# Loops over eight heads in place of pairs of chunks, outputs and state products in turn, a projection stream in another order

## The chip, the cores and the metric

The kernel runs on one core of a Trainium2 chip, alone. The metric is the device time of one execution in microseconds (us). The core has five engines that run side by side and meet in semaphores: TensorE (PE; PEld is its weight load), VectorE (DVE), ScalarE (ACT), GpSimd (POOL) and SyncE (SP), which issues most of the DMAs.

## What is computed

A token embedding, one layer of a gated delta-rule attention with three Householder steps per token, and a mixture of experts, for 16 sequences of 256 tokens with 256 channels. Nearly all of the time goes into the attention. It has 8 heads of 128 channels:

```python
q = _short_conv(x @ Wq, conv_q)            # kernel of 4, then SiLU; k and v likewise, three of each
beta = 2.0 * jax.nn.sigmoid(x @ Wb)
g = -jnp.exp(A_log) * jax.nn.softplus(x @ Wa + dt_bias)
def step(S, inp):                          # one token; S is 128 x 128 for each sequence and head
    S = S * jnp.exp(gt)
    for i in range(3):
        kS = jnp.einsum('bhd,bhde->bhe', ki, S)
        S = S + bi * (ki[..., None] * (vi - kS)[:, :, None, :])
    o = jnp.einsum('bhd,bhde->bhe', qt, S)
    return (S, o)
o = o * rsqrt(mean(o * o) + 1e-05) * rms_weight * silu(x @ Wg)
return o @ Wo
```

## The kernel before

Every engine has its program, written out by hand; what it does is done in that order. `embed` (lines 112 to 390) fetches and normalises the tokens. `attention` (392 to 1077) takes the heads one after the other and each head's 256 tokens in 8 chunks of 32: 64 chunks (`IT`), each for all 16 sequences. With three steps per token a chunk has 96 rows (`R`). The three functions behind it project, route, apply the experts and combine.

Within a chunk `it` the recurrence is a triangular system. Its 12 x 12 diagonal blocks are inverted on VectorE (`lanes`, line 888), one chunk ahead, and travel through DRAM (SyncE's `blocks_out`, `inverses_out`, `inverses_in`); three levels of products (L627, L646, with transposes L656 between) put the inverse together. Then come the products with the state (L663), the solution (L674), the outputs (L683) and the state products (L689), a product that sums squares for the RMS norm (L693), and the Gram matrices of the next chunk (L580), from which VectorE builds the next system (`system`, line 849).

Between these, TensorE works off a stream of items for chunk `it + 2` or `it` through two PSUM banks in turn (`pj`, function `item`): seven projections `c` (L567 with `w_h`, 128 x 512 outputs each), the gate projection `g` (L567 with `w_g`), transposes of values and keys `vn` and `kn` (L571, four each), and decay terms `d` and `s` (L559, L561). ScalarE empties each bank (L724 and L725 for `c`, L733 and L737 for the transposes, L710 to L718 for `d` and `s`, L728 for `g`); item k starts once item k - 2 is emptied. The order is in lists: `PRE` stands ahead of the first level, and of `SLOTS` each level has one list between L627 and L646 and one behind L646:

```python
PRE = [("c", 0), ("vn", 0), ("c", 1), ("vn", 1), ("c", 2), ("vn", 2), ("c", 3), ("vn", 3)]
SLOTS = [([("c", 4), ("kn", 0)], [("c", 5), ("kn", 1)]),
         ([("c", 6), ("kn", 2)], [("kn", 3)]),
         ([("d", 0), ("s", 0)], [("g", 0)])]
```

VectorE's order in a chunk: the convolution's halo (L825), `system` (L853 to L883), a decay (L970), `scale_outputs` of the chunk before (L845, L847), the first convolution, and then in each of two levels the masks (L980) that L646 waits for, a convolution (L838), the subtractions (L987) that the transposes wait for, and another convolution; `lanes`; the right-hand side (L999); two convolutions; four state updates (L1009), one behind each group of L689. ScalarE takes the square roots of `root` (L753) in the middle of `PRE`, copies, the SiLUs (L749), the square of the outputs (L810) and the root of the RMS (L816); GpSimd adds to the squares (L1073) what L693 sums. TensorE issues all sixteen outputs of a chunk (L683, four groups g, one `xs` copy L806 each), then the sixteen state products (four groups).

TensorE, ScalarE, VectorE and GpSimd each run this as a loop of 32 passes with two chunks written out (`pairs`, L459 to L463); registers give the chunk's number to waits, to the slice of `xnT` (chunk number modulo 8) and to the columns of `keep` and `start` (which tell a head's first chunk). SyncE's loop runs over the 8 heads with eight chunks written out.

Of the kernel before, what the change touches and what calls it, by code (L numbers as in the profile page):

```python
# [11 lines left out]
P = 128  # L12
# [379 lines left out]
def attention(nc, t, head, ident, o_dram, sem):  # L392

    with ExitStack() as ctx:
# [155 lines left out]
        def _(pe):  # L550
            def item(kind, a, k, n, it, u):
# [10 lines left out]
                elif kind in "cg":  # L562
                    m = n if kind == "c" else it
# [22 lines left out]
            for n in range(2):  # L586
                for k, (kind, a) in enumerate(FIRST):
                    item(kind, a, n * NF + k, n, None, None)
# [5 lines left out]
            def body(it, u):  # L594
# [3 lines left out]
                def stream(items):  # L598
                    for kind, a in items:
                        if kind == "c" and a == 0:  # L600

                            pe.wait_ge(S["w"], ((it + 2) // NC_ + 1) * 16)
                        if kind == "g":
                            pe.wait_ge(S["wg"], (it // NC_ + 1) * 16)
                        item(kind, a, base + k[0], it + 2, it, u)
                        k[0] += 1
# [72 lines left out]
                for g in range(4):  # L679
# [5 lines left out]
                mm.then_inc(S["o"], 1)  # L685
                for g in range(4):
# [8 lines left out]
            pairs(pe, body)  # L695

        @block.scalar
        def _(act):
            k_parity = [0]

            def item(kind, a, k, n, it, u):
# [4 lines left out]
                if kind == "d":  # L706
                    if not (isinstance(n, int) and n == 0):
# [6 lines left out]
                                         bias=t["start"][:, bass.ds(n, 1)])  # L714
# [4 lines left out]
                elif kind == "c":  # L719
                    if a == 0:  # L720
                        act.wait_ge(S["halo"], n + 1)
                        act.wait_ge(S["wc"], 16 if it is None else ((it + 2) // NC_ + 1) * 16)
# [32 lines left out]
            for n in range(2):  # L755
                for k, (kind, a) in enumerate(FIRST):
                    item(kind, a, n * NF + k, n, None, None)
# [5 lines left out]
            def body(it, u):  # L763
# [3 lines left out]
                def stream(items):  # L767
                    for kind, a in items:
                        item(kind, a, base + k[0], it + 2, it, u)
# [4 lines left out]
                stream(PRE[0:4])  # L774
                root(it + 1, 1 - u)
                stream(PRE[4:])
# [41 lines left out]
            pairs(act, body)  # L818

        @block.vector  # L820
        def _(dve):
            def halo(n):
# [4 lines left out]
                                  t["keep"][:, bass.ds(n, 1)], None, ALU.mult).then_inc(S["halo"], 1)  # L827

            def conv(pos, n):
                tile = ORDER[pos]  # L830
                if pos == 0:
                    dve.wait_ge(S["wc"], (n // NC_ + 1) * 16)
# [124 lines left out]
            for pos in range(TT):  # L957
                conv(pos, 0)
            halo(1)
            system(0, 0)  # L960
            for pos in range(TT):
                conv(pos, 1)
            lanes(0)

            def body(it, u):
                halo(it + 2)
# [3 lines left out]
                dve.tensor_scalar(sdec[:, :], sdn[:, u, :], t["keep"][:, bass.ds(it, 1)], None, ALU.mult  # L970
                                  ).then_inc(S["sdec"], 1)
                scale_outputs(it)
                conv(0, it + 2)
                for lev in range(LEVELS - 1):
# [7 lines left out]
                    conv(2 * lev + 1, it + 2)  # L982
# [7 lines left out]
                    conv(2 * lev + 2, it + 2)  # L990
# [12 lines left out]
                conv(5, it + 2)  # L1003
                conv(6, it + 2)
# [9 lines left out]
            pairs(dve, body)  # L1014
# [3 lines left out]
        def _(pool):  # L1018
# [34 lines left out]
            def body(it, u):  # L1053
# [21 lines left out]
            pairs(pool, body)  # L1075
# [511 lines left out]
```

## Time and profile before

| | |
|---|---|
| time, median of 3 runs | 5063.49 us (5063.31 to 5064.97) |
| the profiled execution: its own time | 5063.5 us |
| the profiled execution: span from first to last instruction | 5061.8 us |
| TensorE busy | 4486.2 us (89%) |
| VectorE busy | 3277.1 us (65%) |
| ScalarE busy | 2726.9 us (54%) |
| GpSimd busy | 880.5 us (17%) |
| mean granted TensorE clock, share of full speed | 0.896 |

The profile is of one execution. Busy time of an engine leaves out what only its sequencer does (waits, branches, register work, issuing DMAs). The loop over chunks runs from about 184 to 4449 us. In a row of the timeline stand start, length, engine, line, operation, what is written and read, the count of records, and in brackets the idle time before it with what ended it; a float32 product leaves two records. Lengths of neighbouring products overlap, so the distance of two starts is the time that the first one takes. A row of a group has busy time, mean length of one record and idle time before. A row of a window has its length, the busy time of each engine with its count, and the granted clock: 1.00 is 2.4 GHz, 0.50 is 1.2 GHz, and what lies between is a window with both.

### The profile page before, as it was taken

How to read it: one execution, taken by the hardware profiler on the slowest of the kernel's cores; microseconds unless marked ns; L12 is line 12 of the kernel's file. 1: busy time of each engine (PE TensorE's matmuls, PEld its weight loads, DVE VectorE, ACT ScalarE, POOL GpSimd, SP SyncE). 2: the span in 40 equal slices, each digit the busy share in tenths (PEclk: the TensorE clock that was granted, in tenths of full speed). 3: DMA queues.
4: the chain of work that ended last, by engine and by line, in shares of the span. 5: the costliest groups of instructions: out<-in, count | busy, mean ns of one | idle time of the engine just before them, and what ended most of it. 6: DMA issues, size and time to landing. Idle time of an engine off the chain costs nothing. (4 is left out here: it accounts for less than half of the span.)

```text
span 5061.8 us, 90250 instructions
## 1 busy us (share of the span) xinstructions
PE 4486.2 (89%) x31444; PEld 3554.8 (70%) x31444; DVE 3277.1 (65%) x7389; ACT 2726.9 (54%) x5407; POOL 880.5 (17%) x713
## 2 busy tenths in 40 slices
PE   2799999999999999999999999999999999987994
PEld 1577777777777777777777777777777777775773
DVE  5777777766677767677666777777766677643111
ACT  2655555565566555555656655555665665532220
POOL 3111111111111111111111111111111111112002
PEclk8899888899899989888998998988988889888997
DMA  3000100000001000010001000100000000043222
GB/s 128 7 12 12 19 12 12 12 18 12 12 12 19 14 12 11 12 20 12 10 12 20 13 12 11 18 13 12 11 17 13 12 12 18 12 150 116 91 84 79
DMA packets 496407, 140.03 MB, mean 28 GB/s; under 512 B 419873, under 2 KB 480801, under 8 KB 495361
## 3 DMA queue, kind: packets, MB, share of 16 engines
q1 hardware_dynamic: 484992, 114.09, 11.0%
q0 software_dynamic: 4608, 12.59, 0.8%
q8 instruction: 328, 5.37, 0.4%
q10 hardware_dynamic: 6272, 6.29, 0.4%
q14 instruction: 207, 1.69, 0.1%
HBM read 76.17 MB, written 56.32 MB: 26 GB/s over the span
## 5 line engine op out<-in xcount | busy, mean ns | idle before, releaser
L567 PE MATMUL pj<-xnT,w_h 128*128 (+1 forms) x1848 | 961.2, 646 | 229.4 <-ACT cv L725 224.3
L838 DVE SCALAR_TENSOR_TENSOR cv<-raw,cw,cv 128x512 f32<-128x512 f32 x1386 | 1133.5, 822 | 34.0 <-ACT cv L725 1.4
L724 ACT COPY raw<-pj 128x512 f32<-128x512 f32 x462 | 273.1, 591 | 867.2 <-PE pj L567 820.2
L567 PEld LDWEIGHTS pj<-xnT,w_h 128*128 128x128 f32 x1848 | 329.7, 198 | 532.1 <-ACT cv L725 276.7
L999 DVE SCALAR_TENSOR_TENSOR xs<-tb,sm,xs 96x128 f32<-96x128 f32 x512 | 138.8, 339 | 481.3 <-PE tb L663 480.9
L1027 POOL TENSOR_TENSOR edx<-edx,qmask 96x512 f32<-96x512 f32 x66 | 82.8, 1254 | 1571.4 <-ACT sdn L718 1571.4
L733 ACT ACTIVATE kd<-pj,sm 96x128 f32<-96x128 f32 x1024 | 287.3, 364 | 87.7 <-PE pj L571 87.7
L1039 POOL TENSOR_TENSOR og<-rt,gate 128x512 f32<-128x512 f32 x65 | 105.2, 1618 | 1260.2 <-DVE rt L847 1260.2
L725 ACT ACTIVATE cv<-pj,cw 128x512 f32<-128x512 f32 x462 | 317.0, 686 | 0.0
L737 ACT ACTIVATE xs<-pj,sm 96x128 f32<-96x128 f32 x1024 | 287.1, 366 | 0.0
L567 PE MATMUL pj<-xnT,w_g 128*128 x256 | 214.0, 984 | 81.1 <-ACT sdn L718 81.1
L683 PE MATMUL ta<-up,xs 128*128 128x32 f32 x2048 | 245.0, 280 | 0.0
L683 PEld LDWEIGHTS ta<-up,xs 128*128 128x128 f32 x2048 | 244.2, 199 | 0.0
L571 PEld LDWEIGHTS pj<-ident,vq 128*96 128x96 f32 x1024 | 120.8, 126 | 140.2 <-issue 140.2
L845 DVE RECIPROCAL rt<-rt 128x512 f32<-128x512 f32 x65 | 217.2, 3342 | 0.3 <-ACT rt L816 0.3
L663 PEld LDWEIGHTS tb<-state,kq 128*128 128x128 f32 x1024 | 174.5, 256 | 56.6 <-issue 56.6
L571 PEld LDWEIGHTS pj<-ident,kq 128*96 128x96 f32 x1024 | 123.6, 134 | 122.5 <-issue 122.2
L1073 POOL TENSOR_TENSOR osq<-osq,qsq 128x512 f32<-128x512 f32 x64 | 81.8, 1278 | 701.6 <-ACT osq L810 701.6
L980 DVE TENSOR_TENSOR p<-wa_,lmask 48x384 f32<-48x384 f32 (+1 forms) x128 | 70.0, 547 | 195.4 <-PE wa_ L627 195.4
L749 ACT ACTIVATE kq<-cv 128x512 f32<-128x512 f32 x264 | 193.9, 816 | 2.6 <-DVE cv L838 2.6
L627 PE MATMUL wb_<-zt,up 96*96 96x48 f32 x2048 | 194.9, 248 | 0.0
L627 PE MATMUL wa_<-zt,up 96*96 96x48 f32 x2048 | 189.8, 246 | 0.0
(275 smaller groups left out, 9842.9 us busy)
## 6 DMA issues: line engine op xcount, KB each, us to landing
o_dram<-og SPq DMA_DIRECT2D x64, 256.0 KB, 3.5
o_in<-o_dram SPq DMA_DIRECT2D x64, 256.0 KB, 4.9
zd_dram<-zl SPq DMA_DIRECT2D x65, 144.0 KB, 2.2
ud_dram<-up SPq DMA_DIRECT2D x520, 9.0 KB
zt<-zd_dram SPq DMA_DIRECT2D x520, 9.0 KB
w1s<-in_L_ffn_w SPq DMA_DIRECT2D x8, 1024.0 KB, 6.4
w2s<-in_L_ffn_w SPq DMA_DIRECT2D x8, 1024.0 KB, 9.8
w_h<-in_w_heads SPq DMA_DIRECT2D x9, 896.0 KB, 4.9
```

Of the source, the lines that this page charges most:

```text
L567: mm = pe.matmul(bank, w, src, start=(h2 == 0), stop=(h2 == KD_ - 1))
L571: mm = pe.transpose(bank[0:R, j * HD:(j + 1) * HD], src[:, 4 * a + j, :], ident[:, :])
L627: mm = pe.matmul(GW[g][0:R if lev > 0 else R // 2, j * R // 2:(j + 1) * R // 2], lhs, lo_hi(zt, lev, 0)[:, b], start=True, stop=True)
L663: mm = pe.matmul(KSB[g][:, j * HD:(j + 1) * HD], kq[:, u, b, :], state[:, b, :], start=True, stop=True)
L683: mm = pe.matmul(o_ps[:, b * C:(b + 1) * C], xs[:, b, :], up[:, u, b, R:], start=True, stop=True)
L724: act.copy(raw[:, tile, :, CS - 1:], bank)
L725: ins = act.mul(cv[:, tile, :, :], bank, cw[:, tile, CS - 1:CS])
L733: ins = act.mul(kd[:, b, :], bank[0:R, j * HD:(j + 1) * HD], sm[:, u, 3, b:b + 1])
L737: ins = act.mul(xs[0:R, b, :], bank[0:R, j * HD:(j + 1) * HD], sm[:, u, 4, b:b + 1])
L749: act.activation(dst, cv[:, tile, :, :], ACT.Silu).then_inc(S["silu"], 1)
L838: dve.scalar_tensor_tensor(out=cv[:, tile, :, :], in0=raw[:, tile, :, i:i + C], scalar=cw[:, tile, i:i + 1], in1=cv[:, tile, :, :], op0=AL ...
L845: dve.reciprocal(rt[:, :], rt[:, :]).then_inc(S["rr"], 1)
```

## The change

`pairs` becomes `heads`: a loop of 8 passes over the heads in which all eight chunks are written out, on each of the four engines, with `hint_back_edge=True`. The body is handed h and c beside `it = h * 8 + c`, so that the slice of `xnT`, the columns of `keep` and `start` (now 8 wide) are constants, and waits for a new head's weights (`w`, `wc`, `wg`) stand only in the chunk that needs them. TensorE alternates between outputs and state products. The lists of the stream are dealt anew: two `c` items open `PRE`, which has two `vn` in place of four; transposes follow the first level's L646, `c` 5 and `c` 6 move one place on, `kn` 3 stands ahead of `d`, and `s` behind the last level. ScalarE's `root` comes after three items instead of four.

```diff
-PRE = [("c", 0), ("vn", 0), ("c", 1), ("vn", 1), ("c", 2), ("vn", 2), ("c", 3), ("vn", 3)]
-SLOTS = [([("c", 4), ("kn", 0)], [("c", 5), ("kn", 1)]),
-         ([("c", 6), ("kn", 2)], [("kn", 3)]),
-         ([("d", 0), ("s", 0)], [("g", 0)])]
+PRE = [("c", 0), ("c", 1), ("vn", 0), ("c", 2), ("vn", 1), ("c", 3)]
+SLOTS = [([("c", 4), ("vn", 2)], [("vn", 3), ("kn", 0)]),
+         ([("c", 5), ("kn", 1)], [("kn", 2), ("c", 6)]),
+         ([("kn", 3), ("d", 0)], [("s", 0), ("g", 0)])]
...
-            t["keep"] = sb("keep", [P, IT + 2])
-            t["start"] = sb("start", [P, IT + 2])
+            t["keep"] = sb("keep", [P, NC_])
+            t["start"] = sb("start", [P, NC_])
...
-        def pairs(eng, body):
-
-            with eng.Fori(0, IT // 2) as i:
-                for u in range(2):
-                    body(i * 2 + u, u)
+        def heads(eng, body):
+
+            with nc.Fori(0, H, engines=[eng.engine], hint_back_edge=True) as h:
+                for c in range(NC_):
+                    body(h * NC_ + c, c % 2, h, c)
...
-                        src = t["xnT"][:, h2, bass.ds(m % NC_, 1), :].rearrange("p a c -> p (a c)")
+                        src = t["xnT"][:, h2, m, :]
...
-                        if kind == "c" and a == 0:
+                        if kind == "c" and a == 0 and c == NC_ - 2:
 
-                            pe.wait_ge(S["w"], ((it + 2) // NC_ + 1) * 16)
-                        if kind == "g":
-                            pe.wait_ge(S["wg"], (it // NC_ + 1) * 16)
+                            pe.wait_ge(S["w"], (h + 2) * 16)
+                        if kind == "g" and c == 0:
+                            pe.wait_ge(S["wg"], (h + 1) * 16)
...
-                for g in range(4):
+                def outputs(g):
                     pe.wait_ge(S["xo"], 4 * it + g + 1)
                     for j in range(4):
                         b = 4 * g + j
                         mm = pe.matmul(o_ps[:, b * C:(b + 1) * C], xs[:, b, :], up[:, u, b, R:],
                                        start=True, stop=True)
-                mm.then_inc(S["o"], 1)
-                for g in range(4):
+                    if g == 3:
+                        mm.then_inc(S["o"], 1)
+
+                def updates(g):
                     for j in range(4):
                         b = 4 * g + j
                         mm = pe.matmul(SUB[g][:, j * HD:(j + 1) * HD], kd[:, b, :], xs[0:R, b, :],
                                        start=True, stop=True)
                     mm.then_inc(S["su"], 1)
+
+                outputs(0)
+                outputs(1)
+                updates(0)
+                outputs(2)
+                updates(1)
+                outputs(3)
+                updates(2)
+                updates(3)
...
-                stream(PRE[0:4])
+                stream(PRE[0:3])
                 root(it + 1, 1 - u)
-                stream(PRE[4:])
+                stream(PRE[3:])
...
-                                  t["keep"][:, bass.ds(n, 1)], None, ALU.mult).then_inc(S["halo"], 1)
+                                  t["keep"][:, c:c + 1], None, ALU.mult).then_inc(S["halo"], 1)
```

## Rows read from the trace of the kernel before

**Rows 1.** The page's head and its line of the engines' busy time.
```profile
span 5061.8 us, 90250 instructions
...
PE 4486.2 (89%) x31444; PEld 3554.8 (70%) x31444; DVE 3277.1 (65%) x7389; ACT 2726.9 (54%) x5407; POOL 880.5 (17%) x713
```

**Rows 2.** Records of line L693: min, median, max ns, first and last start.
```profile
L693 PE MATMUL tb<-osq,one_d x128: 591/593/595, 252.9 to 4445.1; 128*128 128x512 f32 x128
```

**Rows 3.** TensorE's timeline, two chunks in the middle of the loop.
```profile
2516.58 1.03 PE L580 MATMUL wa_<-kq 128*96 128x128 f32 x8
...
2523.43 1.98 PE L567 MATMUL pj<-xnT,w_h 128*128 x4 [1.04 <-ACT cv L725]
...
2535.67 0.60 PE L571 MATMUL pj<-ident,kq 128*96 128x128 f32 x4
2536.20 1.55 PE L646 MATMUL wa_<-p,yc 48*96 48x48 f32 x16
...
2539.04 3.64 PE L567 MATMUL pj<-xnT,w_h 128*128 x4
...
2556.40 1.12 PE L559 MATMUL pj<-gtri,suf 32*128 32x512 f32 x2
...
2561.18 1.98 PE L567 MATMUL pj<-xnT,w_g 128*128 x4 [1.96 <-ACT sdn L718]
...
2581.79 1.11 PE L580 MATMUL wa_<-kq 128*96 128x128 f32 x8 [0.30 <-DVE state L1009]
...
2590.79 1.98 PE L567 MATMUL pj<-xnT,w_h 128*128 x4 [2.31 <-ACT cv L725]
...
2650.19 1.04 PE L580 MATMUL wa_<-kq 128*96 128x128 f32 x8
```

**Rows 4.** Busy time of PE, PEld, DVE, ACT, POOL by window, then PEclk.
```profile
2539.00:2543.00 4.00, 4.00 (x11) 1.85 (x10) 2.72 (x4) 0.28 (x1) 0.00 (x0) 0.57 0.09 21
...
2549.20:2556.40 7.20, 7.20 (x86) 7.15 (x84) 5.39 (x16) 4.92 (x13) 0.00 (x0) 1.00 0.01 2
```

**Rows 5.** TensorE's groups within the loop, 184 to 4450 us.
```profile
L567 PE MATMUL pj<-xnT,w_h 128*128 x1792 | 934.6, 646 | 224.1 <-ACT cv L725 224.1
...
L567 PE MATMUL pj<-xnT,w_g 128*128 x256 | 214.0, 984 | 81.1 <-ACT sdn L718 81.1
...
L663 PE MATMUL tb<-state,kq 128*128 128x128 f32 x1024 | 167.7, 333 | 0.0
...
L663 PE MATMUL ta<-state,kq 128*128 128x128 f32 x1024 | 124.8, 275 | 0.0
...
L689 PE MATMUL wa_<-xs,kd 96*128 96x128 f32 x512 | 122.2, 420 | 0.0
L689 PE MATMUL wb_<-xs,kd 96*128 96x128 f32 x512 | 112.8, 396 | 0.0
...
L689 PE MATMUL ta<-xs,kd 96*128 96x128 f32 x512 | 101.8, 360 | 0.0
...
L689 PE MATMUL tb<-xs,kd 96*128 96x128 f32 x512 | 73.3, 289 | 0.0
...
L674 PE MATMUL wa_<-xs,yt 96*96 96x128 f32 x512 | 66.5, 272 | 0.0
```

**Rows 6.** VectorE's waits: us in total, times, longest.
```profile
DVE raw L825 <- issue: 61.1, 31, 2.2
```

**Rows 7.** ScalarE's groups within the loop.
```profile
L724 ACT ACT_TABLE_LOAD x32 | 41.1, 1283 | 195.4 <-PE pj L567 179.9 <-DVE sm L870 8.8 <-DVE sm L867 6.7
```

**Rows 8.** VectorE's timeline in the chunk of rows 3.
```profile
2516.96 0.40 DVE L825 TENSOR_SCALAR raw<-raw,keep 128x336 f32<-128x336 f32 x1
...
2535.07 0.54 DVE L980 TENSOR_TENSOR p<-wa_,lmask 48x384 f32<-48x384 f32 x1
```

**Rows 9.** Square on ScalarE, from the loop's groups; GpSimd's sum, from the page.
```profile
L810 ACT ACTIVATE osq<-ta 128x512 f32<-128x512 f32 x64 | 38.2, 597 | 85.1 <-PE ta L683 85.1
...
L1073 POOL TENSOR_TENSOR osq<-osq,qsq 128x512 f32<-128x512 f32 x64 | 81.8, 1278 | 701.6 <-ACT osq L810 701.6
```

More of the change, by code:

```diff
@@ L550, in _, with item @@
         def _(pe):
-            def item(kind, a, k, n, it, u):
+            def item(kind, a, k, n, it, u, c):
                 bank = pj[:, k_parity[0] % 2, :]
@@ L587, in _ @@
                 for k, (kind, a) in enumerate(FIRST):
-                    item(kind, a, n * NF + k, n, None, None)
+                    item(kind, a, n * NF + k, n, None, None, n - 2)
                 if n == 0:
@@ L592, in _, with body @@
                         pass
-            def body(it, u):
+            def body(it, u, h, c):
                 base = it * NS + N0
@@ L599, in stream @@
                     for kind, a in items:
-                        if kind == "c" and a == 0:
-                            pe.wait_ge(S["w"], ((it + 2) // NC_ + 1) * 16)
-                        if kind == "g":
-                            pe.wait_ge(S["wg"], (it // NC_ + 1) * 16)
-                        item(kind, a, base + k[0], it + 2, it, u)
+                        if kind == "c" and a == 0 and c == NC_ - 2:
+                            pe.wait_ge(S["w"], (h + 2) * 16)
+                        if kind == "g" and c == 0:
+                            pe.wait_ge(S["wg"], (h + 1) * 16)
+                        item(kind, a, base + k[0], it + 2, it, u, c)
                         k[0] += 1
@@ L691, in body @@
                     mm.then_inc(S["su"], 1)
+                outputs(0)
[6 more added lines that the diff above has]
+                updates(3)
                 pe.wait_ge(S["oqs"], it + 1)
                 pe.matmul(rms_ps, t["one_d"][:, :], osq[:, :], start=True, stop=True).then_inc(S["rms"], 1)
-            pairs(pe, body)
+            heads(pe, body)
         @block.scalar
@@ L699, in _, with item @@
             k_parity = [0]
-            def item(kind, a, k, n, it, u):
+            def item(kind, a, k, n, it, u, h, c):
                 bank = pj[:, k_parity[0] % 2, :]
@@ L713, in item @@
                     ins = act.activation(edx[:, :, R:], bank.rearrange("p (b c) -> p b c", b=B), ACT.Exp,
-                                         bias=t["start"][:, bass.ds(n, 1)])
+                                         bias=t["start"][:, (c + 2) % NC_:(c + 2) % NC_ + 1])
                 elif kind == "s":
@@ L721, in item @@
                         act.wait_ge(S["halo"], n + 1)
-                        act.wait_ge(S["wc"], 16 if it is None else ((it + 2) // NC_ + 1) * 16)
+                        if it is None:
+                            act.wait_ge(S["wc"], 16)
+                        elif c == NC_ - 2:
+                            act.wait_ge(S["wc"], (h + 2) * 16)
                     tile = ORDER[a]
@@ L756, in _ @@
                 for k, (kind, a) in enumerate(FIRST):
-                    item(kind, a, n * NF + k, n, None, None)
+                    item(kind, a, n * NF + k, n, None, None, None, n - 2)
                 for pos in range(TT):
@@ L761, in _, with body @@
                     root(0, 0)
-            def body(it, u):
+            def body(it, u, h, c):
                 base = it * NS + N0
@@ L768, in stream @@
                     for kind, a in items:
-                        item(kind, a, base + k[0], it + 2, it, u)
+                        item(kind, a, base + k[0], it + 2, it, u, h, c)
                         k[0] += 1
@@ L816, in body, with halo @@
                 act.activation(rt[:, :], rms_ps, ACT.Sqrt, bias=t["eps_rms"][:, :]).then_inc(S["rt"], 1)
-            pairs(act, body)
+            heads(act, body)
         @block.vector
         def _(dve):
-            def halo(n):
+            def halo(n, c):
                 dve.wait_ge(S["conv"], NCV * n)
@@ L826, in halo, with conv @@
                                   raw[:, :, :, C:].rearrange("p t b w -> p (t b) w"),
-                                  t["keep"][:, bass.ds(n, 1)], None, ALU.mult).then_inc(S["halo"], 1)
-            def conv(pos, n):
+                                  t["keep"][:, c:c + 1], None, ALU.mult).then_inc(S["halo"], 1)
+            def conv(pos, n, h, c):
                 tile = ORDER[pos]
-                if pos == 0:
-                    dve.wait_ge(S["wc"], (n // NC_ + 1) * 16)
+                if pos == 0 and h is None:
+                    dve.wait_ge(S["wc"], 16)
+                elif pos == 0 and c == NC_ - 2:
+                    dve.wait_ge(S["wc"], (h + 2) * 16)
                 dve.wait_ge(S["item_out"], place(n, "c", pos) + 1)
@@ L957, in _, with body @@
             for pos in range(TT):
-                conv(pos, 0)
-            halo(1)
+                conv(pos, 0, None, None)
+            halo(1, 1)
             system(0, 0)
             for pos in range(TT):
-                conv(pos, 1)
+                conv(pos, 1, None, None)
             lanes(0)
-            def body(it, u):
-                halo(it + 2)
+            def body(it, u, h, c):
+                halo(it + 2, (c + 2) % NC_)
                 system(it + 1, 1 - u)
@@ L969, in body @@
                 dve.wait_ge(S["item_out"], it * NS + NF)
-                dve.tensor_scalar(sdec[:, :], sdn[:, u, :], t["keep"][:, bass.ds(it, 1)], None, ALU.mult
+                dve.tensor_scalar(sdec[:, :], sdn[:, u, :], t["keep"][:, c:c + 1], None, ALU.mult
                                   ).then_inc(S["sdec"], 1)
                 scale_outputs(it)
-                conv(0, it + 2)
+                conv(0, it + 2, h, c)
                 for lev in range(LEVELS - 1):
@@ L981, in body @@
                                           ).then_inc(S["p2m"], 1)
-                    conv(2 * lev + 1, it + 2)
+                    conv(2 * lev + 1, it + 2, h, c)
                     for g in range(2):
@@ L989, in body @@
                             ALU.subtract).then_inc(S["zadd"], 1)
-                    conv(2 * lev + 2, it + 2)
+                    conv(2 * lev + 2, it + 2, h, c)
                 lanes(it + 1)
@@ L1002, in body @@
                     ins.then_inc(S["r"], 1)
-                conv(5, it + 2)
-                conv(6, it + 2)
+                conv(5, it + 2, h, c)
+                conv(6, it + 2, h, c)
                 for g in range(4):
@@ L1012, in body @@
                     ins.then_inc(S["state"], 1)
-            pairs(dve, body)
+            heads(dve, body)
             scale_outputs(IT)
@@ L1051, in _, with body @@
             pool.wait_ge(S["gate"], 1)
-            def body(it, u):
+            def body(it, u, h, c):
                 pool.wait_ge(S["item"], it * NS + N0)
@@ L1073, in body @@
                 pool.tensor_tensor(osq[:, :], osq[:, :], qsq[:, :], ALU.add).then_inc(S["oqs"], 1)
-            pairs(pool, body)
+            heads(pool, body)
             pool.wait_ge(S["item_out"], IT * NS + N0)
```

2 lines of the change are left out of this document (1 added, 1 removed).

## Prediction

> **What bounds the kernel now.** I read the page first: the profiled execution spans 5061.8 us (5063.5 as timed, the 1.7 us between lie outside the span), and that is the median of the runs shown, so a sum made against it needs no scaling. TensorE is busy 89% of it [rows 1]. All that the change touches is the loop over the 64 chunks, so I went next to a mark that each chunk leaves once, the product for the RMS sum (L693, two records a chunk): from 252.9 to 4445.1 us are 63 steps of 66.5 us [rows 2]. The loop is some 4260 us of the span; the rest stays as it is.
>
> Then TensorE's timeline of one chunk [rows 3]. The chunk that opens at 2516.58 closes at 2581.79: 65.21 us. The next one opens behind the loop's branch and lasts to 2650.19: 68.40 us. So two things have a price here: what the branch adds, and what lies inside 65 us. Inside, TensorE is almost never idle. It waits 1.04 us ahead of the second c item (for ScalarE to empty the bank), about as much ahead of the two that follow, and 1.96 us ahead of the gate item. The rest is work, but some of it is twice as long as the like of it elsewhere: the c item at 2539.04 takes 3.64 us, the one at 2523.43 takes 1.98. That is the granted clock: 0.57 over 2539 to 2543, that is mostly at the lower of the two levels (1.2 instead of 2.4 GHz), and 1.00 over 2549.2 to 2556.4 [rows 4].
>
> How much the clock costs is read from groups of like products [rows 5]. L674 and L689 are both 96 rows by 128 columns and come equally often. L674's first group takes 66.5 us for 512 records; the four of L689 take 101.8 + 122.2 + 112.8 + 73.3 = 410.1 where 4 x 66.5 = 266 would do: 144 us too much. L689 stands right behind the outputs (L683), 32 short products in a row. The gate item (w_g): 214.0 us where 64 x 1.98 = 127 would do, 87 too much; behind it the first half of L663 takes 167.7 and the second 124.8, 43 too much. The gate comes behind d, s, the short products of the last level and the wait. The c items (w_h): 934.6 where 448 x 1.98 = 887 would do, 48 too much; the dear one above stands behind the first level's L646. In sum 322 us, 5 us of each chunk, are paid for a clock that fell after stretches of short products or idle time.
>
> **The change part by part.**
>
> *Loops.* 32 branches become 8. By the pair above one costs 3.2 us, by the mean 2 x (66.54 - 65.21) = 2.7; I take 2.7, as it rests on all chunks. It has its parts in the rows: VectorE stands 61.1 us over 31 branches (2.0 each) ahead of L825, its first instruction of a pair, with nothing to wait for [rows 6]; and ScalarE loads a table ahead of the first c evacuation in 32 of the 64 chunks, 1.28 us each [rows 7], for which the second c item waits 2.31 instead of 1.04 us [rows 3]. 24 branches less: 65 us. The 8 left are hinted; no row shows what a hint does, so each costs between 0 and 2.7, 22 us in all; I take the middle. Together 76 us, between 65 and 86. Indices and waits that become constants cost nothing on TensorE and ScalarE, which have work queued there; on VectorE, ahead of L825, they would show as idle time in chunks without a branch, and there is none.
>
> *Outputs and state products alternate.* The work stays, the order becomes o0 o1 u0 o2 u1 o3 u2 u3. The longest stretch of outputs alone is halved, and 96 x 128 products stand between. Does the clock hold? The nearest row is 2549.2 to 2556.4: the second level's L646, transposes, the third level's L627, all but the transposes products of 48 columns, and 1.00 all through [rows 4]. So short products broken up by denser ones do not pull it down. Bounds 0 and 144 us; I take 120, nearer that row, for the two outputs at the head still stand together. The price: the last output ends two groups (some 1.8 us) later, and with it Square, GpSimd's sum and L693, which TensorE used to find ready. Square and sum take 0.60 + 1.28 us [rows 9] beside the 1.8 us of u2 and u3, two hand-overs come on top: a wait between 0 and 0.6 us ahead of L693, and I take 0.4. The next term shows that VectorE hides it; uncovered it is 26 us. VectorE takes its state updates as each product lands, four in turn as before.
>
> *Stream dealt anew, ahead of L646.* Two groups of transposes (0.53 us each, from 2535.67 to 2536.20 [rows 3]) leave the stretch ahead of the first L646, and as two c items now open it, one of three waits for a bank goes: TensorE is there 2 us earlier. But L646 needs VectorE's masked product. VectorE runs without a gap from L825 at 2516.96 to L980 at 2535.07, which ends at 2535.61 [rows 8]; L646 starts at 2536.20 [rows 3]. So 0.6 us is all that can be had, and in the new order VectorE is late next: TensorE will stand over 1 us ahead of L646. With the state updates ending 0.2 us later after the last product, 0.35 us of a chunk is left: 22 us, between 0 and 38.
>
> *Behind L646.* The two groups of transposes land here, and nothing hides them: 2 x 0.53 x 64 = 68 us lost. In return no c item stands right behind L646: transposes do, and they lose little at the lower clock. Of the 48 us of the c items I take 40 back (0 to 48).
>
> *Tail.* d now stands behind a group of transposes, s behind the last level. The wait of the gate item stays: from d at 2556.40 to the gate at 2561.18 are 4.8 us of ScalarE's two exponentials and their table, in the old order as in the new. The stretch of thin work is cut in two by the transposes, but its second half with the wait remains. Of 87 + 43 = 130 us I take half, 65 (0 to 130).
>
> Here a rule speaks against the change. At 2549.2 to 2556.4 the transposes between L646 and L627 are all that is dense, and the clock stays at 1.00 [rows 4]. The Trainium skill, TensorE: Matmul & The Clock Gate, Part 4 (PE-mode transpose), says that a transpose does not count as TensorE activity in the way a product does. By that rule the transposes moved behind L646 and ahead of d would hold nothing up; the row speaks against it, and the second rival says what that would cost.
>
> Sum: 76 + 120 + 22 - 68 + 40 + 65 = 255 us. 5063.5 - 255 = 4808 us.
>
> **The rivals.**
>
> *The clock gives nothing at the products and the gate.* Alternating leaves the clock low, now through outputs and products, and the new wait ahead of L646 adds idle time. For it: L689 is dear in all four groups [rows 5], and the gate item at 1.96 us of idle time [rows 3]. Against it: [rows 4]. Then 76 + 22 - 68 + 40 = 70 us are left: 4993 us.
>
> *Transposes hold nothing up.* Tail and c items give nothing, alternation does: 76 + 120 + 22 - 68 = 150, 4913 us.
>
> *The long body.* Each body is four times as long. If VectorE stands at each chunk's start as it now does at each pair's (2.7 us, 64 times for 32: 86 us more instead of 76 less), and the clock gives nothing as in the first rival, the sum is 86 + 68 - 22 - 40 = 92 us slower: 5156. It decides once a chunk loses over 1.1 us with the clock as before, over 4 us with it mended. Against: L825's idle time falls on 31 starts and on none of the chunks in between, so code in a line is not waited for.
>
> *More than that.* Every term at its good end: 86 + 144 + 38 - 68 + 48 + 130 = 378, 4685 us.
>
> **How the numbers follow.** Forecast 0.60 (its own range 4740 to 4880), clock gives nothing 0.18, transposes 0.09, long body 0.06, more 0.07. The range 4700 to 4995 takes in the first three and leaves the last two out. About 0.2% is what a measurement of this kernel can tell from no change. Faster: all but the long body and a little of the first rival, in which 70 us may also be lost by waits not seen: 0.91; within 0.2%: 0.02; slower: 0.07.
>
> **What would show it.** Loops: L825's idle time in 7 chunk starts at most, L724's table load 8 times. Alternation: L689's groups near 66.5 us each for 512. Stream: idle time ahead of the first L646, over 1 us, ended by VectorE's L980; c items near 1.98 us throughout. Tail: the gate group nearer 165 us than 214. A chunk without a branch lasts some 62.5 us. It is wrong if L689 stays at 400 us, if L646 waits much longer than 1.5 us, or if VectorE or ScalarE shows idle time with no releaser inside a body.

## The result, and the profile after

The changed kernel takes 5051.6 us (median of 20 runs) beside 5064.5 us for the kernel before in the same runs: a ratio of 0.9973 [0.9961, 0.9986]. It is faster, by 13 us where 255 were forecast, and the time lies outside the range. It also scatters more: nineteen of its twenty runs lie between 5021 and 5083 us and one at 5103, those of the kernel before within 4 us. The profiled execution took 5026.1 us, 25 under the median, so the tables below flatter the change by about that much.

The page of the changed kernel, its head and busy times, against [rows 1]:

```profile
span 5022.0 us, 89202 instructions
...
PE 4456.5 (89%) x31444; PEld 3539.7 (70%) x31444; DVE 3277.6 (65%) x7389; ACT 2686.2 (53%) x5359; POOL 880.4 (18%) x713
```

TensorE leaves the same 31444 records and is busy for only 30 us less. Its mean granted clock is 0.905 of full speed, before it was 0.896. TensorE's waits (us in total, times, longest):

```profile
PE pj L567 <- ACT cv L739: 105.4, 128, 1.2
PE pj L567 <- ACT edx L724: 104.7, 64, 1.6
PE wa_ L646 <- DVE p L996: 86.0, 64, 1.7
...
PE tb L704 <- POOL osq L1089: 13.4, 52, 0.3
```

The wait for a bank fell from 224.1 us [rows 5] to 105.4. In its place stands the wait that was foreseen: 86.0 us ahead of the first L646, for VectorE's masked product (L980 before, L996 now). The product for the RMS sum (L693 before, L704 now) waits 0.3 us, as foreseen. TensorE's groups within the loop, against [rows 5]:

```profile
L567 PE MATMUL pj<-xnT,w_h 128*128 128x512 f32 x1792 | 882.4, 622 | 105.4 <-ACT cv L739 105.4
...
L567 PE MATMUL pj<-xnT,w_g 128*128 128x512 f32 x256 | 201.8, 935 | 104.7 <-ACT edx L724 104.7
L663 PE MATMUL tb<-state,kq 128*128 128x128 f32 x1024 | 170.0, 337 | 0.0
...
L691 PE MATMUL wb_<-xs,kd 96*128 96x128 f32 x512 | 83.9, 314 | 0.0
L691 PE MATMUL wa_<-xs,kd 96*128 96x128 f32 x512 | 83.4, 313 | 0.0
L691 PE MATMUL tb<-xs,kd 96*128 96x128 f32 x512 | 78.0, 303 | 0.0
L691 PE MATMUL ta<-xs,kd 96*128 96x128 f32 x512 | 72.8, 286 | 0.0
```

The state products (L689 before) now take 318.1 us in sum instead of 410.1, and the c items 882.4 instead of 934.6: 92 and 52 us gained. The tail hardly moved: gate item 201.8 (214.0), first half of L663 170.0 (167.7). What took the gain away are groups that the prediction had no loss at the low clock for: the first L646 itself and what stands behind it. (The groups of L571, L656 and L627 also count the same work at other places of a chunk.) In the same view of the changed kernel:

```profile
L627 PE MATMUL wb_<-zt,up 96*96 96x48 f32 x2048 | 214.8, 263 | 0.0
L627 PE MATMUL wa_<-zt,up 96*96 96x48 f32 x2048 | 209.4, 260 | 0.0
...
L571 PE MATMUL pj<-ident,kq 128*96 128x128 f32 x1024 | 174.6, 299 | 0.0
L571 PE MATMUL pj<-ident,vq 128*96 128x128 f32 x1024 | 173.5, 297 | 7.3 <-ACT cv L739 7.3
L656 PE MATMUL tb<-ident,zt 96*96 96x96 f32 x1024 | 136.4, 290 | 0.0
...
L656 PE MATMUL ta<-ident,zt 96*96 96x96 f32 x1024 | 122.5, 271 | 0.0
L646 PE MATMUL wb_<-p,yc 48*96 48x48 f32 x1024 | 121.8, 280 | 0.0
L646 PE MATMUL wa_<-p,yc 48*96 48x48 f32 x1024 | 107.4, 259 | 86.0 <-DVE p L996 86.0
```

The same view of the kernel before has:

```profile
L627 PE MATMUL wb_<-zt,up 96*96 96x48 f32 x2048 | 194.9, 248 | 0.0
L627 PE MATMUL wa_<-zt,up 96*96 96x48 f32 x2048 | 189.8, 246 | 0.0
L571 PE MATMUL pj<-ident,kq 128*96 128x128 f32 x1024 | 158.5, 279 | 0.0
L571 PE MATMUL pj<-ident,vq 128*96 128x128 f32 x1024 | 153.6, 273 | 0.0
...
L656 PE MATMUL tb<-ident,zt 96*96 96x96 f32 x1024 | 106.5, 247 | 0.0
L656 PE MATMUL ta<-ident,zt 96*96 96x96 f32 x1024 | 105.4, 246 | 0.0
L646 PE MATMUL wa_<-p,yc 48*96 48x48 f32 x1024 | 99.5, 247 | 0.0
L646 PE MATMUL wb_<-p,yc 48*96 48x48 f32 x1024 | 98.2, 246 | 0.0
```

The same products, the same count of records: L656 takes 47 us more, L627 39.5, L571 36, this L646 31.5, together 154. TensorE's timeline of the changed kernel shows where, in one of the dearest chunks:

```profile
2445.74 1.56 PE L646 MATMUL wa_<-p,yc 48*96 48x48 f32 x16 [1.44 <-DVE p L996]
2447.14 2.00 PE L646 MATMUL wb_<-p,yc 48*96 48x48 f32 x16
2449.07 1.09 PE L571 MATMUL pj<-ident,vq 128*96 128x128 f32 x4
...
2450.81 1.49 PE L656 MATMUL tb<-ident,zt 96*96 96x96 f32 x8
...
2453.37 2.69 PE L627 MATMUL wa_<-zt,up 96*96 96x48 f32 x16
...
2458.42 3.55 PE L567 MATMUL pj<-xnT,w_h 128*128 128x512 f32 x4
```

And the windows of that stretch (length, busy time of PE, PEld, DVE, ACT, POOL, then the granted clock):

```profile
2441.88:2445.70 3.82, 2.42 (x10) 1.15 (x8) 3.75 (x5) 1.80 (x5) 3.62 (x3) 1.00 0.26 41
2445.74:2449.07 3.33, 3.33 (x32) 3.24 (x32) 3.04 (x5) 0.35 (x2) 0.84 (x1) 0.84 0.50 54
2449.07:2462.25 13.18, 13.18 (x66) 11.06 (x66) 5.99 (x9) 3.96 (x11) 0.00 (x0) 0.52 0.03 6
2462.25:2471.09 8.84, 8.84 (x90) 7.82 (x89) 6.13 (x19) 6.10 (x15) 0.00 (x0) 1.00 0.01 3
```

TensorE stands still for 1.44 us, does the 16 thin products of L646 (32 records), and within them the clock falls to the lower level (1.2 GHz). It stays there for 13 us, through transposes and L627, and is back behind a c item that takes 3.55 us. In the kernel before, in the chunk of [rows 3], the clock fell behind L646 without a wait, and a c item stood right there: it took 3.64 us [rows 3], the window around it has 0.57, and from 2549.2 on the clock is full [rows 4].

Not every chunk looks like this. From the first L646 to the third level's L627, 17 of 63 chunks take 16.1 to 16.2 us, 16 take 17.8, 15 take 19.3 to 19.4, 3 take 21.1 and 12, that one among them, 22.7; before, 30 took 15.8 and 33 took 17.4 to 17.5. All 17 short ones have the same wait of 1.44 us, and their clock holds (1.00 from 2648.7 to 2665.0 in one of them). In the 15 dearest the c item is dear too; in the 31 between, the clock is back before it, during the transposes of L656 or right behind them (in the chunk below the granted clock is 0.50 up to 2523.1 and 1.00 from there on):

```profile
2515.49 2.13 PE L646 MATMUL wa_<-p,yc 48*96 48x48 f32 x16 [1.44 <-DVE p L996]
...
2521.84 1.43 PE L656 MATMUL tb<-ident,zt 96*96 96x96 f32 x8
2523.11 0.82 PE L656 MATMUL ta<-ident,zt 96*96 96x96 f32 x8
```

By stretches of a chunk (mean of 63 chunks, us; each stretch runs from the start of one product in TensorE's timeline to the start of the next one named, and "chunk" is the sum):

| kernel | L693 to first L646 | to third level's L627 | to L674 | to L683 | to L693 | chunk |
|---|---|---|---|---|---|---|
| before | 22.00 | 16.64 | 15.09 | 3.50 | 9.32 | 66.54 |
| after | 20.28 | 18.80 | 15.07 | 3.50 | 8.12 | 65.78 |

Times 64: the first stretch gained 110 us, the second lost 138, the third gained 1, the last gained 77. That is some 50 us within the loop (48 over the 63 chunks measured); outside them the changed span is 8 us longer, which leaves the 40 us between the two spans.

### The profile page after: what moved, and what is told of

Its sections match the earlier page's. It is cut to its first block and busy times, and to the rows that moved or that the text cites. A ratio compares the mean times of both kernels' runs of the same rounds, so it can differ in the third digit from the quotient of the medians.

```text
span 5022.0 us, 89202 instructions
## 1 busy us (share of the span) xinstructions
PE 4456.5 (89%) x31444; PEld 3539.7 (70%) x31444; DVE 3277.6 (65%) x7389; ACT 2686.2 (53%) x5359; POOL 880.4 (18%) x713
## 3 DMA queue, kind: packets, MB, share of 16 engines
q14 instruction: 197, 1.61, 0.1%
## 5 line engine op out<-in xcount | busy, mean ns | idle before, releaser
L567 PE MATMUL pj<-xnT,w_h 128*128 128x512 f32 x1848 | 909.1, 622 | 110.5 <-ACT cv L739 105.4
L738 ACT COPY raw<-pj 128x512 f32<-128x512 f32 x462 | 273.7, 592 | 868.8 <-PE pj L567 795.5
L567 PE MATMUL pj<-xnT,w_g 128*128 128x512 f32 x256 | 201.8, 935 | 104.7 <-ACT edx L724 104.7
L683 PEld LDWEIGHTS ta<-up,xs 128*128 128x128 f32 x2048 | 254.6, 199 | 0.0
L683 PE MATMUL ta<-up,xs 128*128 128x32 f32 x2048 | 254.5, 274 | 0.0
L663 PEld LDWEIGHTS tb<-state,kq 128*128 128x128 f32 x1024 | 178.4, 260 | 62.2 <-issue 62.2
L627 PE MATMUL wb_<-zt,up 96*96 96x48 f32 x2048 | 214.8, 263 | 0.0
L627 PE MATMUL wa_<-zt,up 96*96 96x48 f32 x2048 | 209.4, 260 | 0.0
L571 PEld LDWEIGHTS pj<-ident,vq 128*96 128x96 f32 x1024 | 123.7, 135 | 118.9 <-issue 69.3
L627 PEld LDWEIGHTS wa_<-zt,up 96*96 96x96 f32 x2048 | 204.5, 180 | 0.0
L627 PEld LDWEIGHTS wb_<-zt,up 96*96 96x96 f32 x2048 | 204.2, 180 | 0.0
```

Of the source, the lines that this page charges most:

```text
L627: mm = pe.matmul(GW[g][0:R if lev > 0 else R // 2, j * R // 2:(j + 1) * R // 2], lhs, lo_hi(zt, lev, 0)[:, b], start=True, stop=True)
L663: mm = pe.matmul(KSB[g][:, j * HD:(j + 1) * HD], kq[:, u, b, :], state[:, b, :], start=True, stop=True)
L683: mm = pe.matmul(o_ps[:, b * C:(b + 1) * C], xs[:, b, :], up[:, u, b, R:], start=True, stop=True)
L738: act.copy(raw[:, tile, :, CS - 1:], bank)
```

## The experiments

Each kernel below ran four times beside the kernel before (5064 to 5066 us in every batch); medians and ratios are of these. Their stretches are those of the table above; L674 to L683 is left out, 3.50 us in all of them. "After" is the changed kernel:

| kernel | us | to first L646 | to third L627 | to L674 | L683 to L693 | chunk |
|---|---|---|---|---|---|---|
| loops alone | 4988.5 | 20.71 | 17.01 | 14.26 | 9.76 | 65.24 |
| alternation alone | 5121.1 | 24.40 | 16.45 | 15.63 | 7.57 | 67.56 |
| alternation, hinted pairs | 5043.6 | 22.38 | 17.13 | 15.58 | 7.57 | 66.16 |
| stream alone | 5158.2 | 21.18 | 19.14 | 15.01 | 9.32 | 68.16 |
| loops and alternation | 4973.1 | 20.85 | 17.23 | 15.68 | 7.57 | 64.83 |
| the same, convolutions later | 4970.1 | 20.88 | 17.32 | 15.73 | 7.57 | 64.99 |
| loops and alternation, L693 doubled | 4880.2 | 21.53 | 16.76 | 14.19 | 7.57 | 63.55 |
| after, c item doubled | 4915.7 | 20.67 | 17.19 | 14.64 | 8.27 | 64.25 |
| after, convolutions later | 4713.8 | 18.60 | 16.38 | 14.57 | 7.61 | 60.67 |
| convolutions later, outputs first | 4789.3 | 18.41 | 16.33 | 14.44 | 9.45 | 62.14 |
| convolutions later, d earlier | 4551.8 | 18.59 | 16.28 | 12.27 | 7.70 | 58.35 |

**The loops alone.** Of the kernel before, only the loop.

```diff
-            with eng.Fori(0, IT // 2) as i:
-                for u in range(2):
-                    body(i * 2 + u, u)
+            with nc.Fori(0, H, engines=[eng.engine], hint_back_edge=True) as h:
+                for c in range(NC_):
+                    body(h * NC_ + c, c % 2, h, c)
```

> Only the loops over heads with eight chunks written out and the hint; outputs before state products and the old stream. Theory A (the redealt stream gives back what loops and alternation bring): the branches' price goes, 32 times 2.7 us as the hint leaves no idle time at L825: about 86 us less, 4978 us. Rival B (the branches' time was hidden, so the loops bring little): 5040 to 5063 us. Rival C (chunks of equal length settle against the granted clock, whatever the order): a spread of tens of us between runs here too.

4988.5 us, ratio 0.9834 [0.9809, 0.9858]: 77 us less, where the term was 76. The stretch that holds the branch gains 83 us in 64 chunks; the three others cancel out (the tail gains 53, the second and last lose 24 and 28), and outside the loop the span is some 7 us longer. What was saved is the number of passes and not the price of each: the first stretch takes 23.56 us at the start of a pass and 20.36 inside one (before: 23.56 and 20.48). VectorE's stand is gone there, but ScalarE's table load is not, and behind the longer wait for it the second c item meets the low clock:

```profile
2285.25 3.57 PE L567 MATMUL pj<-xnT,w_h 128*128 128x512 f32 x4 [2.18 <-ACT cv L728]
```

Inside a pass it waits 0.90 us and takes 1.98.

**Alternation alone**, in the old loop and the old stream.

```diff
+                outputs(0)
+                outputs(1)
+                updates(0)
+                outputs(2)
+                updates(1)
+                outputs(3)
+                updates(2)
+                updates(3)
```

> Only outputs and state products in turn; pairs of chunks and the old stream. Theory A: the clock holds in the state products in most chunks, as in the trace of the changed kernel where outputs and products took 8.12 us instead of 9.32: 1.2 us in 64 chunks, 77 us less, 4987 us. Rival B (what is gained there is lost at the sum for the norm and behind it): within 15 us of 5064.

5121.1 us, ratio 1.0105 [1.0088, 1.0122]: 55 us slower than the kernel before, where a gain was expected. Its own stretch does what was forecast (9.32 to 7.57 us, 112 us in 64 chunks). Two others give it back: the tail to L674 (15.09 to 15.63), and the head of the chunk (22.00 to 24.40), where TensorE's waits have a new line:

```profile
PE wa_ L580 <- issue: 90.0, 31, 3.2
```

That is the branch's price, which in the kernel before TensorE hardly showed (16.6 and 2.3 us of such waits). TensorE's timeline of this kernel, at a branch:

```profile
2476.06 1.13 PE L704 MATMUL tb<-osq,one_d 128*128 128x512 f32 x2 [0.27 <-POOL osq L1084]
2480.21 2.02 PE L580 MATMUL wa_<-kq 128*96 128x128 f32 x8 [3.02 <-issue]
```

**Alternation with the old loop of pairs hinted**, to see whether that is the branch.

```diff
-            with eng.Fori(0, IT // 2) as i:
+            with nc.Fori(0, IT // 2, engines=[eng.engine], hint_back_edge=True) as i:
```

> Alternation with pairs of chunks and the old stream, as in the run with alternation alone, and the hint on the loop of pairs. Theory (alternation alone was slower because TensorE's sequencer, held at the product for the norm, came later to a branch that takes 3.6 us; 2.9 us of it show as idle time 31 times): the branch becomes cheap, 90 us or more less than 5121, near the run with loops and alternation, 4970 to 5030 us. Rival (alternation is what costs): 5100 to 5120 us.

5043.6 us, ratio 0.9951 [0.9934, 0.9968]: 78 us under alternation alone, with as many branches, a little above what was expected and 70 above loops and alternation together (next run). TensorE's 31 long waits are gone. Its sequencer's branch records (min, median, max ns), first of alternation alone:

```profile
L461 PEldq COMPARE_BRANCH  x32: 79/3619/3936, 319.0 to 4510.4; - x32
```

and of the hinted one:

```profile
L461 PEldq COMPARE_BRANCH  x32: 88/371/412, 319.2 to 4422.0; - x32
```

So the hint takes away what a branch costs TensorE's sequencer. In the changed kernel the eight branches take 360 ns in the median. It does not take away what the start of a pass costs: the 32 table loads stay, and the first stretch takes 24.24 us at a start and 20.58 elsewhere (28.36 and 20.58 without the hint).

**Loops and alternation**, the first two edits together, with the old stream.

> Loops and alternation with the old stream, that is the changed kernel without its stream. Theory A: both gains, 86 + 77 us: about 4900 us, and some 150 us faster than the changed kernel. Rival B: 5030 to 5050 us. Rival C: a spread of tens of us, with a median near that of the changed kernel.

4973.1 us, ratio 0.9824 [0.9808, 0.9840], 15 us under the loops alone where some 90 were expected. The stretch of the products gains 2.19 us a chunk (140 us), but the groups of the tail are dear (TensorE's groups, as above):

```profile
L567 PE MATMUL pj<-xnT,w_g 128*128 128x512 f32 x256 | 233.6, 1066 | 67.6 <-ACT edx L724 67.6
...
L663 PE MATMUL tb<-state,kq 128*128 128x128 f32 x1024 | 182.3, 354 | 0.0
```

The tail, further on in the next chunk, takes 1.42 us more (91 us in all) than with the loops alone, where the same groups are:

```profile
L567 PE MATMUL pj<-xnT,w_g 128*128 128x512 f32 x256 | 195.2, 906 | 95.4 <-ACT edx L713 95.4
...
L663 PE MATMUL tb<-state,kq 128*128 128x128 f32 x1024 | 148.3, 307 | 0.0
```

The gate item went from 195.2 to 233.6, the first half of L663 from 148.3 to 182.3. TensorE's work is the same in both; the time at the low clock has moved.

**The same with the product of L693 made twice**, which adds work and changes no result.

```diff
+                pe.matmul(rms_ps, t["one_d"][:, :], osq[:, :], start=True, stop=True)
```

> Loops and alternation, old stream, and the product for the norm (L693) made twice, 0.86 us more of dense work in each of 64 chunks on TensorE's path. If a chunk's length adds up from its parts: 55 us more, about 5028 us. If slow time moves between stretches so that what one gives another takes (theory of displacement): a change well off 55 us, under 25 or over 85, with slow time at the tail and behind L646 changed against the run without it.

4880.2 us, ratio 0.9636 [0.9620, 0.9652], far from a sum of parts, which would have made it slower. The head of the chunk grows, as it must, by 0.68 us, and the kernel is 93 us faster than the last one. The gate item takes 185.9 us instead of 233.6, L663's first half 155.3 instead of 182.3. Parts of a chunk do not add up here: work at one place changes what the clock costs at another.

**The stream alone**, in the old loop.

```diff
-PRE = [("c", 0), ("vn", 0), ("c", 1), ("vn", 1), ("c", 2), ("vn", 2), ("c", 3), ("vn", 3)]
+PRE = [("c", 0), ("c", 1), ("vn", 0), ("c", 2), ("vn", 1), ("c", 3)]
...
+SLOTS = [([("c", 4), ("vn", 2)], [("vn", 3), ("kn", 0)]),
+         ([("c", 5), ("kn", 1)], [("kn", 2), ("c", 6)]),
+         ([("kn", 3), ("d", 0)], [("s", 0), ("g", 0)])]
```

> Only the stream dealt anew (with ScalarE's root after three items). Theory A: TensorE waits for VectorE's mask ahead of the first L646, the clock falls there and stays low through transposes, L627 and a c item; 1.7 us a chunk lost against what the waits for banks bring: 60 to 130 us more, 5120 to 5190 us. Rival B (the stream is neutral, the loss lies elsewhere): 5050 to 5080 us.

5158.2 us, ratio 1.0184 [1.0167, 1.0201]: 92 us slower, as expected. The second stretch loses 2.50 us a chunk. This is the harmful part of the change: with it, loops and alternation go from 4973.1 to 5051.6.

**The idle time ahead of L646 filled.** In the changed kernel c item 4's products are made twice within the loop; they land on the same bank, and the sum is the same.

```diff
-                    for h2 in range(KD_):
+                    for h2 in [h2 for _ in range(2 if (kind, a) == ("c", 4) and it is not None else 1)
+                               for h2 in range(KD_)]:
```

> The changed kernel with its fifth c item's products made twice, so that TensorE does 1.7 us of dense work in the place where it idled 1.3 us ahead of the first L646. VectorE's order is that of the changed kernel, and L646 starts 0.2 to 0.4 us later than there. Theory A (the idle time is what makes the clock fall behind it): the stretches behind L646 come back near 5.2 and 5.0 us, some 2.2 us a chunk, 140 us less than the changed kernel, 4880 to 4940 us, although there is more to do. Rival (the gain of the run with the convolutions moved came from starting L646 sooner or from VectorE's new order): 5060 to 5090 us.

4915.7 us, ratio 0.9698 [0.9682, 0.9714], 136 us under the changed kernel with 128 products (256 records) more. The first stretch is 0.39 us longer, the second 1.61 shorter, and the first group of L656, L657 in this kernel, comes down from 136.4 us:

```profile
L657 PE MATMUL tb<-ident,zt 96*96 96x96 f32 x1024 | 120.8, 267 | 0.0
```

**The wait taken away instead.** The first five of VectorE's seven convolutions of a chunk move one place later, so that the first no longer stands ahead of the masked product.

```diff
-                conv(0, it + 2, h, c)
...
-                    conv(2 * lev + 1, it + 2, h, c)
+                    conv(2 * lev, it + 2, h, c)
...
-                    conv(2 * lev + 2, it + 2, h, c)
+                    conv(2 * lev + 1, it + 2, h, c)
                 lanes(it + 1)
+                conv(4, it + 2, h, c)
```

> The changed kernel with VectorE's first convolution of a chunk taken out of the stretch ahead of its first mask; the convolutions follow one step later each, the fifth behind the inverses. VectorE's mask is then ready some 3.8 us sooner, and the 1.3 us that TensorE idles in front of the first L646 go. Theory A (that idle time makes the clock fall there): L646 to L627 and the c item behind it come back near 5.1 and 4.9 us of 6.8 and 5.9; with the wait 3 to 4 us a chunk, 4810 to 4890 us. Rival (the clock falls for the thin products of L646 alone): the wait goes, the fall stays: 4960 to 5000 us. Rival (slow time moves elsewhere as between the kernels with loops alone and with alternation): 4950 to 5050 us, with more slow time at the tail.

4713.8 us, ratio 0.9313 [0.9298, 0.9329], 338 us under the changed kernel and better than expected. The line of the wait ahead of L646 is gone, and TensorE's timeline has the same order of work as in the chunk above, at the full clock:

```profile
2449.06 1.55 PE L646 MATMUL wa_<-p,yc 48*96 48x48 f32 x16
...
2452.82 0.83 PE L656 MATMUL tb<-ident,zt 96*96 96x96 f32 x8
...
2454.14 1.48 PE L627 MATMUL wa_<-zt,up 96*96 96x48 f32 x16
```

The stretch from L646 to the third level's L627 takes 16.38 us instead of 18.80 (155 us in 64 chunks), and 58 of 63 chunks now take 16.1 to 16.2; the head takes 18.60 instead of 20.28 (107 us).

**The same shift of the convolutions in loops and alternation with the old stream**, where TensorE doesn't wait for the mask.

> Loops and alternation, the old stream, and VectorE's convolutions one step later as in the other run. In the old stream TensorE does not wait for the mask, so by every theory nothing changes but chance: 4955 to 4990 us. If it is faster by over 30 us, the convolutions' place had a price of its own.

4970.1 us, ratio 0.9812 [0.9795, 0.9828], 3 us from the kernel without the shift. The shift is worth nothing by itself; in the new stream it is the wait that cost.

**Outputs first again**, with the convolutions shifted: the price of alternating where the clock stays up elsewhere.

> The changed kernel with the convolutions one step later, but outputs ahead of state products as before. Tells what alternation is worth where the clock holds elsewhere. If slow time in the products is simply added: 2.2 us a chunk, 140 us more than 4714, 4850 us. If it moves to or from elsewhere, as between the runs with loops alone and with alternation (15 us): 4715 to 4760 us.

4789.3 us, ratio 0.9455 [0.9440, 0.9471]: alternating is worth 75 us here, of 118 in its own stretch (9.45 to 7.61 us). Between the two expectations: part of it is still given back.

**d ahead of the last level, c item 6 behind it**, on top of the shift. ScalarE's exponentials then have run by the time of the gate item.

```diff
-         ([("c", 5), ("kn", 1)], [("kn", 2), ("c", 6)]),
-         ([("kn", 3), ("d", 0)], [("s", 0), ("g", 0)])]
+         ([("c", 5), ("kn", 1)], [("kn", 2), ("d", 0)]),
+         ([("kn", 3), ("c", 6)], [("s", 0), ("g", 0)])]
```

> As the changed kernel with the convolutions one step later, and the decay item d one level earlier with a c item in its old place, so that ScalarE's exponentials are done before the gate item asks for the bank and the tail has a dense item in it. Theory A: the 1.6 us wait ahead of the gate goes and its clock holds more often (up to 1.8 us in gate and L663): some 100 to 200 us below the run with the convolutions moved alone, 4650 to 4780 us. If slow time only moves elsewhere: within 60 us of that run.

4551.8 us, ratio 0.8989 [0.8947, 0.9030]: 10% under both kernels, and 100 us better than the low end of what was expected. The wait ahead of the gate item is gone, a c item stands in the tail, and the dear products are gone (which of the two did it, no run shows):

```profile
L567 PE MATMUL pj<-xnT,w_g 128*128 128x512 f32 x256 | 127.0, 618 | 0.0
...
L663 PE MATMUL ta<-state,kq 128*128 128x128 f32 x1024 | 124.8, 275 | 0.0
L663 PE MATMUL tb<-state,kq 128*128 128x128 f32 x1024 | 124.6, 275 | 0.0
```

127.0 us is what the prediction had worked out for a gate item at the full clock (64 x 1.98), and both halves of L663 are now equal. The mean granted clock of this kernel is 0.965.

## Why the prediction missed

The forecast by the same stretches: one of the two groups of transposes that it put behind L646 lands, net, in the second stretch and one in the tail, 34 us each.

| stretch | forecast | measured |
|---|---|---|
| to first L646 | loops 76, earlier 22: 98 | 110 |
| to third level's L627 | -34 + 40: 6 | -138 |
| to L674 | -34 + 65: 31 | 1 |
| L683 to L693 | 120 | 77 |
| sum | 255 | 50 |

*Loops: right in size.* 76 forecast, 77 measured alone; that it came so near is in part luck, as gains and losses in the other stretches cancelled out, and a start of a pass with the hint still costs 3.2 us in that kernel, where between 0 and 2.7 were forecast. In the changed kernel it costs 0.4 (20.67 us for 20.24), as TensorE then waits 0.5 us instead of 1.44 ahead of L646. There, of the eight hinted branches hardly anything shows: TensorE waits 3.3 us at seven of them in sum, ScalarE's table load at L724 (now L738) came down from 32 [rows 7] to 8, and L825's idle time [rows 6] has no line any more.

*Ahead of L646: right*, within its bounds. What VectorE allows was read rightly, and so was the wait.

*Behind L646: this is the step that failed.* "In return no c item stands right behind L646: transposes do, and they lose little at the lower clock." The c items did give back 52 us, more than the 40 forecast. But transposes and L627 lose, for their length, as much as a c item does: L656's group takes 1.49 us for 0.83, L627's 2.69 for 1.48. A dear c item had been taken for a loss that moving it away would save. In the kernel before the clock was back behind it, and no chunk lost more than 1.7 us; in 15 chunks of the changed kernel the low stretch lasts until the next c item, which is dear in its stead (3.55 us at 2458.42), and in 31 it ends earlier. How much of the 138 us the missing c item costs is not shown, as no run keeps the wait and puts a c item back; without the wait it costs nothing. A row of the kernel before spoke against "little" already, the form of L656's records (min, median, max ns):

```profile
L656 PE MATMUL tb<-ident,zt x1024: 243/246/364, 213.9 to 4415.6; 96*96 96x96 f32 x171
```

*The wait itself was priced at nothing*, the other half of the same failure. "TensorE will stand over 1 us ahead of L646" was foreseen (1.3 us came, 86.0 by 64); that it would cost more behind it than in itself was not (the first rival names the idle time, and prices it at nothing there too). Two runs show the cause from two sides: filled with products the kernel is 136 us faster, and without the wait 338, while the same shift of VectorE's work is worth 3 us where there was no wait. The filled kernel alone would not do, as L693 doubled gained 93 us at another place; the shifted one has no product more. The wait is not all, either: 17 chunks have it and keep the clock, and 33 chunks of the kernel before lost the clock behind L646 without it. With the wait gone the second stretch is 0.26 us under the one before, close to the forecast 6 us of gain in 64 chunks (17).

*Alternation: mechanism right, size off.* 77 us in its stretch within the change, 112 alone, 140 on top of the loops, where 120 were forecast. (The outputs are 16 products in a row; the prediction counts their 32 records.) What the prediction did not have is that with the old stream most of it is given back at the gate item (of 140 us in its stretch, 15 were left in the time), and that in pairs without the hint it makes a branch visible on TensorE. The rival "the clock gives nothing at the products and the gate" falls for the products (318.1 us for 410.1) and comes near for the gate.

*Tail: 65 forecast, some 10 measured* in its groups (gate item -12, L663 +2). The wait stayed, as foreseen (104.7 us now, 81.1 before), and half of the loss was expected to go although the wait stayed. With the wait away and a c item in the tail all of it went; the runs do not tell the two apart, and with the convolutions later there are gate items that take 1.98 us behind a wait of 1.64.

*The long body* is refuted: the loops alone are 77 us faster. *Transposes hold nothing up*, at 4913 us, had the tail right (1 us) and the c items wrong (52 us came back); what it says of transposes is neither confirmed nor refuted: the order L646, transposes, L627 ran at 0.52 in the changed kernel and at full clock with the convolutions later, in the chunk at 2515.49 the clock rose behind thin products and transposes alone, and no run here takes the transposes out. The Trainium skill, TensorE: Matmul & The Clock Gate, Part 4 (PE-mode transpose), says that a transpose doesn't count as activity in the way a product does; these runs don't decide on that.

What stays open: by what rule the clock falls where it falls. The runs show the places and what was done there, not why the same wait costs one chunk nothing and the next 6.5 us, nor why work added at L693 mends the gate item some 45 us later. Nor do they show why the changed kernel scatters by over 1%; another share of short and long chunks from run to run would do it, which was not tested.

## What to carry to other kernels

A product that is dear because the clock is low may stand where the clock comes back (so in 15 of 63 chunks here): before moving it, look at what takes its place, and price that at the low clock too. A new wait on TensorE is not priced by its length where thin products follow: this one lasted 86 us in all, and moving the work ahead of it gave 338. A hint on a loop makes the branch cheap and leaves what else a pass does at its start: here a table load of 1.28 us and what the clock costs behind it. Where parts of a change act through the clock, run them apart and together: here one alone gained 77 us, two alone lost 55 and 92, all three gained 13, and with one further edit 351.

## What was not expected of the hardware

- A hinted branch of a loop costs TensorE's sequencer 0.37 us instead of 3.6 (medians of 32 branches, the same loop), yet the stretch to the first L646 stays 3.7 us longer at the start of a pass. The Trainium skill, Runtime: NRT & Kernel Launch, Instruction fetch mechanics, says that a taken branch to code not held at hand has to fetch it first; the 3.6 us would agree with that, and the hint removes them; the fetch itself is seen in no trace here.
- At the lower level of the clock short products lose too: L656's go from 246 ns to 364 at their longest record, and L627's group in one chunk from 1.48 to 2.69 us.
- Added products made a kernel faster in two cases: L693 made twice by 93 us, a c item's products made twice, in place of idle time, by 136 us.
- The same idle time of 1.44 us ahead of the same products cost the stretch behind it nothing in 17 chunks and 6.5 us in 12.
- The same alternation of the same products changed the time by +55, -15 and -75 us in three surroundings: alone, behind the loops, and with the convolutions later.
